# First row tiles loaded one by one, with layer norm work moved into the first quarters, in a stack of graph layers on one core

## What was changed

The first four row tiles are loaded one by one (each 512 KB, the first of a pair with a semaphore of its own) directly behind x group 0, and x group 1 follows them; the second super is issued ahead of the last part of x. ScalarE and VectorE split row tile 0 first, then group 0, then row tile 1. Group 1's statistics, aggregates, normalisation and split stand behind row tile 1 and in quarters 0 and 1, and group 2's steps move to quarters 1 to 3. TensorE starts with 22 matmuls of 128 columns on the identity, whose result is not used, and then does the product of row tile 0 ahead of the first transposes.

```diff
@@ -43,6 +43,7 @@
     RING0 = 4
     KEEP = 2
     PAIRS = (T - KEEP) // 2
+    WARM = 22
 
     adj_t = adj.rearrange("(t p) c -> p t c", p=P)
     x_t = x_in.rearrange("(t p) d -> p t d", p=P)
@@ -113,6 +114,7 @@
         psE = ctx.enter_context(nc.psum_tensor("psE", [P, 2, BANK], F32))
 
         raw_in = [sem(f"raw_in{s}") for s in range(NRAW)]
+        head_in = [sem(f"head_in{s}") for s in range(2)]
         keep_in = sem("keep_in")
         early_in = sem("early_in")
         x_loaded = [sem(f"x_loaded{q}") for q in range(SL)]
@@ -372,7 +374,8 @@
             def slab(J, first=False, last=False):
                 for I in range(SUP):
                     if I + 1 < SUP:
-                        load_super(J, I + 1, guard=not (first and I == 0))
+                        if not (first and I == 0):
+                            load_super(J, I + 1, guard=True)
                     elif not last:
                         load_super(J + 1, 0, guard=True)
                     if last and 1 <= I <= SL:
@@ -390,10 +393,16 @@
                     store_half(J, I, 0)
                     store_half(J, I, 1)
 
+            def load_first(r):
+                sp.dma_start(raw[:, r // 2, r % 2, :], adj_t[:, r, 0:WIDE]
+                             ).then_inc(head_in[r // 2] if r % 2 == 0 else raw_in[r // 2], 16)
+
             sp.dma_start(x[:, 0:BANK].rearrange("p (t d) -> p t d", d=P), x_t[:, 0:GT, :]).then_inc(x_loaded[0], 16)
+            for r in range(4):
+                load_first(r)
             sp.dma_start(x[:, BANK:WIDE].rearrange("p (t d) -> p t d", d=P), x_t[:, GT:TS, :]).then_inc(x_loaded[1], 16)
-            load_super(0, 0, guard=False)
             sp.dma_start(x[:, WIDE:2 * WIDE].rearrange("p (t d) -> p t d", d=P), x_t[:, TS:2 * TS, :]).then_inc(x_loaded[2], 16)
+            load_super(0, 1, guard=False)
             sp.dma_start(x[:, 2 * WIDE:].rearrange("p (t d) -> p t d", d=P), x_t[:, 2 * TS:, :]).then_inc(x_loaded[3], 16)
             for w, src in ((wi, w_in), (wo, w_out), (w2a, w_l2[0:P, :]), (w2b, w_l2[P:2 * P, :]), (w3, w_l3)):
                 sp.dma_start(w[:, :], src).then_inc(w_in_sem, 16)
@@ -550,7 +559,10 @@
 
             def natural_hi(J, q, first):
                 g = J * SLOTS + q
-                if q % 2 == 0:
+                if first and q in (0, 2):
+
+                    act.wait_ge(head_in[q // 2], 16)
+                elif q % 2 == 0 or first and q < 4:
 
                     act.wait_ge(*nat_landed(J, q))
                 if not (first and q < 2):
@@ -561,7 +573,8 @@
             def slab(J, first=False, last=False):
                 natural_hi(J, 0, first)
                 if first:
-                    split_h(1, pt[:, BANK:2 * BANK], LN0 + 1, ACT.Relu)
+                    split_h(0, pt[:, 0:BANK], LN0, ACT.Relu)
+                    natural_hi(J, 1, first)
                 if not first:
 
                     for b in range(2):
@@ -573,7 +586,7 @@
                 for q in range(SLOTS):
                     g = J * SLOTS + q
                     u = q % 4
-                    if q + 1 < SLOTS:
+                    if q + 1 < SLOTS and not (first and q == 0):
                         natural_hi(J, q + 1, first)
                     if not (first and q < 4):
 
@@ -597,11 +610,10 @@
                     if last and u == 1 and q // 4 >= 3:
 
                         split_group(1, q // 4 - 3)
-                    if first and q % 4 == 1 and 1 <= q // 4 <= NG - 2:
+                    if first and q % 4 == 1 and q // 4 <= NG - 2:
                         n = q // 4 + 1
                         split_h(n, pt[:, n % 2 * BANK:(n % 2 + 1) * BANK], LN0 + n, ACT.Relu)
 
-            split_h(0, pt[:, 0:BANK], LN0, ACT.Relu)
             slab(0, first=True)
             for J in range(1, SL - 1):
                 slab(J)
@@ -833,12 +845,15 @@
             def slab(J, first=False, last=False):
                 natural_lo(J, 0)
                 if first:
-                    split_h(1, pt[:, BANK:2 * BANK], LN0 + 1, True)
+                    split_h(0, pt[:, 0:BANK], LN0, True)
+                    natural_lo(J, 1)
+                    for step in (0, 1):
+                        first_step(1, step)
                 for q in range(SLOTS):
                     g = J * SLOTS + q
                     I, u = q // 4, q % 4
                     ring_t = 2 + q % 2
-                    if q + 1 < SLOTS:
+                    if q + 1 < SLOTS and not (first and q == 0):
                         natural_lo(J, q + 1)
                     by_act = hi_on_act(q, last)
                     if not by_act:
@@ -851,7 +866,13 @@
                         dve.tensor_copy(hi_t, t_dst(q)).then_inc(t_hi, 1)
                     if u == 2 and I >= 1:
                         add_q(J, I - 1, first)
-                    if first and I + 2 < NG:
+                    if first and q == 0:
+                        first_step(1, 3)
+                    if first and q == 1:
+                        split_h(1, pt[:, BANK:2 * BANK], LN0 + 1, True)
+                    if first and I == 0 and u >= 1:
+                        first_step(2, (0, 1, 3)[u - 1])
+                    elif first and 0 < I and I + 2 < NG:
                         first_step(I + 2, u)
                     if first and u == 2 and 1 <= I <= NG - 2:
                         n = I + 1
@@ -920,9 +941,8 @@
 
 
             dve.memset(acc[:, N - BANK:], 0.0).then_inc(acc_zero, 1)
-            for g, step in ((0, 0), (0, 1), (1, 0), (1, 1), (0, 3), (1, 3)):
-                first_step(g, step)
-            split_h(0, pt[:, 0:BANK], LN0, True)
+            for step in (0, 1, 3):
+                first_step(0, step)
             slab(0, first=True)
             for J in range(1, SL - 1):
                 slab(J)
@@ -1153,6 +1173,9 @@
 
                     pe.wait_ge(*nat_landed(J, q))
                     pe.wait_ge(*nat_landed(J, q + 2))
+                    if J == 0 and q == 0:
+                        for h in range(2):
+                            pe.wait_ge(head_in[h], 16)
                 for b in range(2):
                     if not (isinstance(J, int) and J == 0 and q == 0):
 
@@ -1180,6 +1203,8 @@
                         pe.wait_ge(nat_lo, g + 1)
                         tile_product(q, q % 2, q == 0, q == SLOTS - 1,
                                      None if first else J).then_inc(nat_used, 1)
+                        if first and q == 0:
+                            transposes(0, 0)
                     if q == SLOTS + LAG - 1 and not last:
 
                         transposes(J + 1, 0)
@@ -1199,7 +1224,9 @@
                         pe.wait_ge(e_used, e - 1)
                         row_product(G % 2, lambda t, G=G: acc[:, G * BANK + t * P:G * BANK + (t + 1) * P], wi)
 
-            transposes(0, 0)
+            for n in range(WARM):
+
+                pe.matmul(psE[:, 0, 0:P], ident[:, :], ident[:, :], start=True, stop=True)
             slab(0, first=True)
             pe.wait_ge(w_in_sem, 16 * 6)
             for J in range(1, SL - 1):
```

## The program it belongs to

```python
# x: [4096, 128] float32, adj: [4096, 4096] float32
h = relu(layernorm(x));  x = x + (adj / rowsum) @ h @ W_in + (adj.T / colsum) @ h @ W_out
h = relu(layernorm(x));  x = x + (adj.T @ h) * (1 / colsum)[:, None]
h = relu(layernorm(x));  x = x + concat([h, adj @ h], axis=1) @ W2
h = relu(layernorm(x))
n = adj @ h;             x1 = silu(n @ W3 + b3)
n = adj @ x1;            x = x + silu(n @ W3 + b3)
```

## Baseline

| what | value |
|---|---|
| median of 3 runs | 1271.91 us (1270.79 to 1272.4) |
| the profiled execution | 1270.93 us |
| span of the profile | 1269.1 us |
| TensorE busy | 1233.1 us, 97% |
| VectorE busy | 977.3 us, 77% |
| ScalarE busy | 890.3 us, 70% |
| data moved from and to HBM | 285 GB/s over the span |

### One profiled run, no edit

How to read it: one execution, slowest core, us unless ns; L and a number is a source line. 1 busy time by engine, 2 the same in 40 slices (tenths; PEclk the granted TensorE clock), 3 DMA queues, 4 the chain that set the end, 5 groups by cost and what they waited for, 6 DMA issues and landing times.

```text
span 1269.1 us, 16306 instructions
## 1 busy us (share of the span) xinstructions
PE 1233.1 (97%) x6080; PEld 1021.1 (80%) x6080; DVE 977.3 (77%) x1262; ACT 890.3 (70%) x1474; POOL 119.2 (9%) x164
## 2 busy tenths in 40 slices
PE   6999999999999999999999999999998999999998
PEld 5888888888888887787787787888887888888886
DVE  7998777787777888997888989574646956449887
ACT  5777777777777888777787787565536745348774
POOL 1010000000000223202112211010101000000000
PEclk9999999999999999999999999999998999999999
DMA  9877778878878977999999998785656868658794
GB/s 290 304 290 287 266 269 292 298 267 299 299 266 314 340 290 277 307 341 319 305 316 310 328 345 324 256 300 198 239 194 229 305 229 297 256 212 326 267 391 170
DMA packets 116655, 362.17 MB, mean 285 GB/s; under 512 B 5728, under 2 KB 12640, under 8 KB 116576
## 3 DMA queue, kind: packets, MB, share of 16 engines
q1 hardware_dynamic: 112352, 359.03, 78.9%
q10 hardware_dynamic: 4224, 2.10, 0.6%
HBM read 291.90 MB, written 69.21 MB: 285 GB/s over the span
## 4 chain that ended last, share of the span: by engine, by line
PE 45%; DVE 8%; ACT 3%; issue 2%; POOL 2%; POOLq 0%; ACTq 0%; DVEq 0%
PE psP L1116 12%; PE psT L1116 8%; PE psQ L1116 6%; PE psP L1118 6%; PE psT L1118 4%; PE psQ L1118 3%; DVE lo L1002 3%; PE psE L1127 1%; DVE lo L1031 1%; ACT acc L544 1%; ACT hi L665 1%; DVE x L790 1%; DVE hj_lo L1002 1%; DVE stats L754 1%; ACT hi L695 1%
## 5 line engine op out<-in xcount | busy, mean ns | idle before, releaser
L1031 DVE TENSOR_TENSOR lo<-raw,hi 128x1024 fp32r<-128x1024 f32 x231 | 276.7, 1221 | 117.4 <-ACT hi L695 116.7
L695 ACT ACTIVATE hi<-raw 128x1024 fp32r<-128x1024 f32 x231 | 240.5, 1057 | 127.9 <-PE psT L1118 75.5
L1116 PE MATMUL psP<-hi,h_hi 128*128 128x512 f32 x614 | 205.3, 415 | 6.9 <-DVE lo L1002 3.6
L878 DVE TENSOR_TENSOR lo<-stage,hi 128x1024 fp32r<-128x1024 f32 x128 | 156.2, 1220 | 70.2 <-ACT hi L592 69.3
L1116 PE MATMUL psP<-lo,h_hi 128*128 128x512 f32 x614 | 190.8, 392 | 0.0
L1118 PE MATMUL psP<-hi,h_lo 128*128 128x512 f32 x614 | 189.5, 390 | 0.0
L818 DVE TENSOR_TENSOR lo<-raw,hi 128x1024 fp32r<-128x1024 f32 x128 | 155.7, 1216 | 5.2 <-ACT hi L558 5.2
L584 ACT ACTIVATE stage<-psT 128x512 f32<-128x512 f32 x256 | 148.8, 587 | 8.9 <-PE psT L1162 8.1
L1162 PE MATMUL psT<-ident,raw 128*128 128x128 f32 x1024 | 134.2, 274 | 12.5 <-DMA raw<-in_adj_dram 12.4
L592 ACT ACTIVATE hi<-stage 128x1024 fp32r<-128x1024 f32 x72 | 76.2, 1058 | 97.5 <-PE psQ L1092 97.3
L1162 PEld LDWEIGHTS psT<-ident,raw 128*128 128x128 f32 x1024 | 119.5, 141 | 29.0 <-issue 13.0
(11 more groups left out here) (194 smaller groups left out, 1855.0 us busy)
## 6 DMA issues: line engine op xcount, KB each, us to landing
raw<-adjT_scratch SPq DMA_DIRECT2D x144, 1024.0 KB, 5.1
raw<-in_adj_dram SPq DMA_DIRECT2D x124, 1024.0 KB, 7.5
adjT_scratch<-stage SPq DMA_DIRECT2D x64, 1024.0 KB, 5.2
keep<-in_adj_dram SPq DMA_DIRECT2D x4, 1024.0 KB, 11.4
keep<-adjT_scratch SPq DMA_DIRECT2D x3, 1024.0 KB, 4.9
out_dram<-x ACTq DMA_DIRECT2D x8, 256.0 KB, 4.5
acc<-adjT_scratch SPq DMA_DIRECT2D x1, 1024.0 KB, 7.2
x<-in_x_dram SPq DMA_DIRECT2D x2, 256.0 KB, 3.2
```

Source lines behind the costliest of these rows:

```text
L695: act.activation(hi_at(place2(n)), tile2(n), ACT.Copy).then_inc(a_hi, 1)
L878: dve.tensor_tensor(lo_t, t_dst(q), f32(hi_t), ALU.subtract).then_inc(t_lo, 1)
L1031: dve.tensor_tensor(lo_at(place2(n)), tile2(n), f32(hi_at(place2(n))), ALU.subtract).then_inc(a_lo, 1)
L1116: pe.matmul(dst[:, b, :], wh, m[:, half[b]], start=opens, stop=False)
```

## Expected

TensorE was taken as the bound: a 3.9 us early lead, mostly given back, leaves 1.2 us at the third product; with a few tenths from earlier second loads, 1.5 us saved, giving 1270.4 us, range 1267.8 to 1272.7.

## On the chip

The kernel needs nearly the same time, 0.2% less.

The changed kernel takes 1267.32 us (median of 16 runs, 1266.16 to 1270.46). The kernel before, with 16 runs of its own, takes 1270.01 us (1268.58 to 1272.4), 1.9 us less than the median of the three runs shown above. The ratio is 0.998, 95% interval [0.9972, 0.9987]: 2.5 us saved, between 1.7 and 3.6 (the medians differ by 2.7 us). The profiled execution took 1266.61 us, span 1264.8 us.

A forecast was written before the change was run, and what follows sets the result against it.

The forecast's parts named there:

- What TensorE gains early reaches the end: TensorE after the first four row tiles: it hardly idles again (39.96 of 40 us busy), so an early gain lasts.
- At full clock product and transposes end near 12.8 us, a lead of 3.9 us: First product and first transposes on TensorE: 2.15 us at full clock instead of 4.30 us, ending 3.9 us earlier.
- Most of it is given back in the first quarters: First quarters: ScalarE's copies (about 1.6 us) and VectorE's added group 1 work (about 3.0 us) take back most of the lead.
- my sum: Start of the third product: near 18.6 us instead of 19.85 us, 1.2 us earlier, after the early lead is mostly given back.
- the 1.6 us that I gave to ScalarE's copies: Second transposes on TensorE: they follow the first at once and wait about 1.6 us over two sets for ScalarE.
- Tile 0 lands at about 6.8 us, tile 3 at 11.7 us: First row tile loads: estimated landings, letting the first product start near 9.8 us and the transposes at 11.7 us.
- Earlier second loads may add a few tenths: Earlier loads of the second super: a few tenths of a us more, making 1.5 us in all.
- The warm-up may not hold: Identity matmuls at TensorE's start: ending near 6.3 us, about 3.5 us early, the clock may fall; gain then about 0.3 us.
- The price that I named for the other side: Third product at half clock behind VectorE's added 3.0 us: 1 to 2 us later, about 1273.5 us; chance of slower 0.05.

## Looking back

### Why the gain was larger than predicted

The main cause of the outcome: TensorE, which is busy almost without a pause from its first product to the end, does its first product and transposes by 11.92 us instead of 16.74 us, and 2.42 us of that survive the first quarters. This lead (how much earlier an instruction of TensorE starts than in the kernel before), read at the product of the sixth row tile at 31 us, stands until past 400 us; the measured saving is 2.5 us (1.7 to 3.6) of 1270.0. Three parts of the change were put back one at a time, in one trace each, and each time most of the lead or all of it went:

- The identity matmuls put the clock at full speed: a 512-column matmul of the first product took 0.40 us with them and 0.63 us without, and without them the lead at the sixth product was 0.77 us.
- x group 1 behind the row tiles: with its load and its normalisation ahead of them again, and with 37 identity matmuls to keep the clock full, the lead was 0.20 us, of which these longer matmuls account for up to 0.5 us.
- The early issue of the second super: with it alone put back behind the rest of x, the lead was -0.86 us.

These losses do not add up to the gain, since the parts lean on each other. The identity matmuls alone, on the kernel before, ended at -3.16 us, because TensorE ran ahead of its data, idled 3.06 us and fell to half clock. What the early second super brings alone was not run.

- "What TensorE gains early reaches the end": right as far as the traces show it. The lead at the sixth product stayed within 0.1 us past 400 us; behind that, waits that differ from execution to execution cover it.
- "At full clock product and transposes end near 12.8 us, a lead of 3.9 us": right in kind, 11.92 us and 4.82 us measured.
- "Most of it is given back in the first quarters, since VectorE gets 3.0 us of group 1's work and the second transposes wait for ScalarE; third product near 18.6 us, 1.2 us earlier than before": this is the step that failed, by size. The third product came at 17.04 us, 2.81 us earlier: 0.9 us of the difference to my sum is the earlier end of product and transposes, and the rest a give-back up to the third product of 2.0 us and not 2.7. The give-back is real, 4.82 to 2.42 us by the sixth product, and is the chain over VectorE, GpSimd and ScalarE: with group 1's normalisation moved behind row tile 2's low part the third product came at 16.01 us and the fourth 0.78 us later than in the changed kernel. Of the 1.6 us that I gave to ScalarE's copies TensorE showed 0.34 us of waiting ahead of the second transposes and 0.2 us within them (1.24 us for eight against 1.03); the wait at the third product, 1.27 us, was for VectorE.
- "Tile 0 lands at about 6.8 us, tile 3 at 11.7 us", which the start of that sum rests on: too late. These two times do not fit one rate of landing: at my own 2.7 us per MB tile 3 would follow tile 0 by 4.1 us, at 10.9. Measured, tile 0 landed at 5.8 us and tile 3 at 9.9 us, so the rate was right and the start 1 us too late; the transposes began at 10.89 us, right behind the product and with no wait for a load, and x group 1's statistics at 10.82 us. Why the first tile came so early is open. With the second super issued late, tile 3 did land at 11.9 us, the statistics began at 12.82 us and the third product at 19.37 us.
- "Earlier second loads may add a few tenths": the other mis-sized term. It is not a small extra but what lets a lead pass at all. With the second super put back late the lead at the sixth product fell by 3.3 us (2.42 to -0.86), of which 2.3 us stood already at the third product and about 1 us came from waiting for the super itself. The rows that say why were in the trace of the kernel before:

```profile
3.49 5.08 SPq L397 DMA_DIRECT2D x<-in_x_dram  x1
8.61 5.20 SPq L399 DMA_DIRECT2D wi<-in_L_gnn_W_in_dram  x1
...
16.23 0.95 SPq L357 DMA_DIRECT2D raw<-in_adj_dram  x2
...
26.48 1.06 PE L1162 MATMUL psT<-ident,raw 128*128 128x128 f32 x8
```

The issue of the last part of x took SyncE's queue from 3.49 to 8.57 us and that of the first weight 5.20 us more, and the super stood behind both, out at 16.23 us. Its second half landed at 26.4 us, and the fifth transposes, which need it, started at 26.48 us: whatever TensorE had won before would have ended at this landing. In the changed kernel the super went out at 4.58 us and had landed by 17.6 us:

```profile
4.58 3.25 SPq L359 DMA_DIRECT2D raw<-in_adj_dram  x2
```

- "The warm-up may not hold; it ends near 6.3 us, 3.5 us ahead of the first product": the numbers were wrong and the loss did not come. It ran 7.06 us and ended at 8.57 us, 0.83 us ahead. I counted one instruction for each matmul, as for the transposes, and a float32 matmul of this kind shows as two; the trace before shows its four-matmul row products as x8. The fear itself was sound: with x group 1 ahead again the gap grew to 3.69 us and the product ran at half clock.
- The price that I named for the other side, the third product 1 to 2 us later than before, did not come: it was 2.81 us earlier, and even without the identity matmuls 0.85 us earlier.
- The absolute time lies 3.1 us under my 1270.4 us and just outside the range (1267.32 us against 1267.8), by two errors. The larger has nothing to do with the change: the kernel before, measured 16 times, is at 1270.01 us and not at the 1271.91 us of three runs, 1.9 us. The other is the gain, 2.7 us between the medians and not 1.5, which alone would have stayed inside the range.
- What the first product's place ahead of the transposes brings is small: with the transposes first again the lead was 2.24 instead of 2.42 us, though that product started 1.25 us later. Its early start is not on the chain that sets the third product.

On the clock the trace agrees with the Trainium skill's "TensorE: Matmul & The Clock Gate", section "What's actually happening", which has the array throttled by default and released by activity: the transposes took 1.94 us with TensorE idle before them and 1.03 us behind the identity matmuls and the first product. The identity matmuls themselves passed from half to full clock while they ran: their instructions started 0.21 us apart at first and 0.11 us apart from about 5.5 us on.

The Trainium skill's "TensorE: Matmul & The Clock Gate", section "Loop structure matters more than you think", has a wait for a DMA in the loop drop the clock; the identity matmuls on the kernel before show it in this kernel, 3.06 us of waiting and then 1.20 us for two 512-column matmuls that take 0.71 us at full clock.

Left open: how much of the give-back belongs to the landing of x group 1 and how much to VectorE's own load, as landings differ by 1.2 us between executions that load alike; what the early super and the loading of row tiles one by one bring by themselves, which no run separates; and how much of the total the spread of later waits hides. Ratios on the chips of the experiments are uncertain by 0.1 to 0.3%, more than most of the differences between these kernels, so that the saving of 2.5 us and the lead of 2.42 us agree, but no run shows that nothing else adds to or takes from the total.

### What to carry to other kernels

Speeding up the first block of the bounding engine only pays if the next loads are already out: look at how long each issue holds the queue (here 5.1 us for one load of x and 5.2 us for the weight behind it) before counting the lead as won. Fill the idle start of TensorE with matmuls up to just before its first real work, and size them by measured time, not by calls: too few leave a gap in which the clock can fall (3.69 us did), too many push the real work back (by up to 0.5 us here). When work is moved between stages, redo the landing times with the new order of loads rather than scaling the old ones, and follow the chain over all helping engines to the first wait of the bounding one.

### What the runs showed of the hardware that I had not expected

- A 128-column float32 matmul of identity and identity shows as two instructions: 22 of them gave 44 and took 7.06 us, across both clock levels.
- After idle stretches of 0.83, 1.30 and 1.35 us the clock was still full; after 3.06 and 3.69 us the next matmuls were at half. The length of the gap alone does not tell: after 4.03 us the clock was at half at once in the kernel before and only after the first four matmuls in the changed one. With the second super issued late, 3.20 us near 582 us left it at half (0.79 us for the first 512-column matmul, 0.63 for the next) and 3.26 us near 635 us left it full (0.50 and 0.39 us).
- In the trace of the kernel before, the granted clock reads 1.00 from 12.4 to 16 us though its 512-column matmuls take 0.63 us, 0.43 us apart, and later ones 0.39 us, 0.23 us apart; where the clock had first been full and fell, the same column read 0.50. At the start of a trace the durations tell the clock, not that column.
- In the kernel before, and with the second super issued late, one issue of a 1 MB load of x held SyncE's queue for 5.1 and 4.4 us, and that of the 64 KB weight behind it for 5.2 and 5.3 us; the first 1 MB loads of a pair of row tiles took 0.5 us each. What an issue takes depends on what stands ahead of it: in the changed kernel, behind the second super (3.25 us for its two loads), the same load of x took 1.81 us and the weight 7.60 us.
